# Router logits from gate·x plus (gate·up projection)·inner, and a new order of the work around them

**Profile.** How to read it: one execution, slowest core, us unless ns; L and a number is a source line. 1 busy time by engine, 2 the same in 40 slices (tenths; PEclk the granted TensorE clock), 3 DMA queues, 4 the chain that set the end, 5 groups by cost and what they waited for, 6 DMA issues and landing times.

```text
span 101.9 us, 2158 instructions
## 1 busy us (share of the span) xinstructions
PE 93.2 (91%) x747; PEld 83.8 (82%) x747; DVE 55.9 (55%) x143; ACT 53.6 (53%) x100; POOL 61.3 (60%) x84
## 2 busy tenths in 40 slices
PE   6999999998898899999999999999999999999800
PEld 2635778695588799999999999999999999999700
DVE  0047889999507778988757667553331133302390
ACT  5025699703678585576757484848386663210000
POOL 6998600005777787787778787877777772360000
PEclk9999999999999999999999999999999999999999
DMA  2999999983522123811110212233331111003822
GB/s 65 290 423 431 418 431 415 333 291 134 58 65 53 41 53 54 334 56 52 32 52 28 51 42 50 44 52 52 52 59 51 51 51 35 26 27 100 334 105 103
DMA packets 4460, 13.75 MB, mean 135 GB/s; under 512 B 1073, under 2 KB 1202, under 8 KB 3682
## 3 DMA queue, kind: packets, MB, share of 16 engines
q1 hardware_dynamic: 2514, 9.86, 25.7%
q0 software_dynamic: 1504, 3.13, 13.2%
q10 hardware_dynamic: 432, 0.62, 1.8%
HBM read 11.04 MB, written 2.57 MB: 134 GB/s over the span
## 4 chain that ended last, share of the span: by engine, by line
PE 68%; DVE 15%; DMA 9%; issue 3%; POOL 1%; ACT 1%; POOLq 0%; DVEq 0%
PE py L856 18%; PE gu L838 13%; PE gu L827 8%; PE gu L828 8%; PE gu L829 8%; DMA xg<-table,src_idx 3%; DMA late<-y_rows 3%; DVE base L669 3%; PE px L808 3%; PE gu L684 3%; DMA y_rows<-late,dst_idx 2%; PE gu L680 2%; DVE hot_slot L573 1%; PE gu L690 1%; PE py L703 1%
## 5 line engine op out<-in xcount | busy, mean ns | idle before, releaser
L320 POOL DMA_INDIRECT xg<-table,src_idx x23 | 25.4, 1105 | 18.5 <-DVE src_idx L588 11.8
L328 POOL DMA_INDIRECT y_rows<-late,dst_idx x23 | 25.3, 1101 | 9.9 <-issue 5.8
L629 DVE TENSOR_TENSOR h<-silu,gu 128x512 f32<-128x512 f32 x23 | 15.6, 686 | 22.6 <-PE gu L838 13.9
L856 PE MATMUL py<-w_raw,h 128*128 x184 | 23.1, 276 | 0.0
L856 PEld LDWEIGHTS py<-w_raw,h 128*128 128x128 f32 x184 | 21.7, 192 | 0.2 <-issue 0.2
L827 PE MATMUL gu<-xh,w_hi 128*128 128x256 f32 x64 | 18.7, 293 | 0.5 <-issue 0.4
L829 PE MATMUL gu<-xh,w_lo 128*128 128x256 f32 x64 | 18.1, 283 | 0.0
L828 PE MATMUL gu<-xl,w_hi 128*128 128x256 f32 x64 | 18.1, 283 | 0.0
L412 ACT ACTIVATE silu<-gu 128x512 f32<-128x512 f32 x23 | 13.7, 595 | 6.4 <-PE gu L829 3.2
L419 ACT ACTIVATE late<-py,slot_gate 128x128 f32<-128x128 f32 x23 | 8.4, 367 | 12.6 <-PE py L856 11.3
L838 PE MATMUL gu<-xs,wide 128*128 128x128 f32 x112 | 13.9, 278 | 0.7 <-ACT xs L408 0.7
(11 more groups left out here) (142 smaller groups left out, 117.8 us busy)
## 6 DMA issues: line engine op xcount, KB each, us to landing
w_raw<-in_w SPq DMA_DIRECT2D x6, 1024.0 KB, 9.9
table<-xr SPq DMA_DIRECT2D x2, 264.0 KB
wide<-in_x_cols SPq DMA_DIRECT2D x1, 512.0 KB, 4.2
ws_raw<-in_ws SPq DMA_DIRECT2D x1, 512.0 KB, 4.9
base<-in_x_rows SPq DMA_DIRECT2D x1, 512.0 KB, 3.9
late<-y_rows SPq DMA_DIRECT2D x2, 256.0 KB, 3.7
late<-y_rows ACTq DMA_DIRECT2D x2, 256.0 KB, 4.0
out<-base SPq DMA_DIRECT2D x2, 256.0 KB, 2.0
```

The lines of the kernel that those rows point to most:

```text
L320: nc.gpsimd.indirect_dma_start(out=xg[:, u], out_offset=None, in_=table, in_offset=bass.IndirectOffsetOnAxis(ap=src_idx[:, u:u + 1], axis= ...
L328: nc.gpsimd.indirect_dma_start(out=y_rows, out_offset=bass.IndirectOffsetOnAxis(ap=dst_idx[:, u:u + 1], axis=0), in_=yb[:, u], in_offset=None,
L629: tt(h[:, i % 2, F * half:F * half + F], silu[:, n % 2], gu[:, 2 + n % 2], ALU.mult).then_inc(mix_done, 1)
L856: ins = mm(py[:, m % 2, 0:D], h[:, i % 2, stride * c + P * k:stride * c + P * k + P], w2_raw[:, bass.ds(e, 1), P * c:P * c + P].rearrange( ...
```

**Timings so far.**

| what | us |
|---|---|
| time, median of 3 runs (lowest, highest) | 103.27 (103.06, 103.72) |
| the profiled execution's own time | 103.74 |
| its span | 101.9 |
| PE busy (share of the span) | 93.2 (91%) |
| DVE busy | 55.9 (55%) |
| ACT busy | 53.6 (53%) |
| POOL busy | 61.3 (60%) |
| PE busy in 20 to 28 us | 7.03 of 8.00 |
| PE busy in 34 to 62 us and in 62 to 97 us | 27.51 of 28.00 and 34.45 of 35.00 |

**Task.**

```python
# cond: B=2, S=512, D=128, H=32, C=64
w_down = down_project[None] * (conditions @ down_gamma)[:, None] + (conditions @ down_beta)[:, None]
inner  = relu(einsum('bsd,bdh->bsh', x, w_down))
w_up   = up_project[None] * (conditions @ up_gamma)[:, None] + (conditions @ up_beta)[:, None]
x2     = einsum('bsh,bhd->bsd', inner, w_up) + x
# ffn: T=1024 tokens, E=8 experts, F=512, top 2
logits = x2 @ gate_W.T
top_v, top_i = top_k(softmax(logits), 2)
routed = sum over the chosen e of gate_e * ((silu(x2 @ w1_e) * (x2 @ w3_e)) @ w2_e)
shared = sum over n of (silu(x2 @ w1_s[n]) * (x2 @ w3_s[n])) @ w2_s[n] / 8
out    = x + 0.5 * shared + 0.5 * routed
```

**Change tried.**

- The logits are formed as gate·x plus (gate·w_up)·inner, accumulated in PSUM, so that they don't read x2T. The product gate·w_up needs the up projection with features on partitions: two small matmuls give its gamma and beta columns, VectorE copies them, ScalarE scales the transposed up projection (now loaded with the parameters).
- x2T of the second sequence is added after the experts are chosen (`x2_add(1)`), its low part is taken while the dispatch runs, and `x2_lo(0)` stands behind the choice too.
- TensorE's queue: the x_lo matmuls of phases 0 and 1 and the row transposes of the second sequence stand behind the place counts and wait for `x2_done` 4. Ahead of the dispatch stand the high and w_lo parts of phases 4 and 5 (before: all of phase 4, the high part of phase 5).
- The u half of phases 4 and 5 is copied to SBUF by ScalarE and multiplied by VectorE in a later tile (`first_mix(2)`), where VectorE read PSUM before. The high part of sequence 1 (`x2_hi(1)`) stands in ScalarE's queue between phases 0 and 1, and the row copies behind phase 1.
- The shared w2 is loaded early, the experts' w2 after the table is stored.

The diff, without the declarations of new tiles and semaphores and the host's layout of the parameters:

```diff
@@ -246,7 +251,7 @@
             sp.dma_start(ws13_raw[:], ws13).then_inc(ws13_in, 16)
             for e in range(0, E, 2):
                 sp.dma_start(w13_raw[:, e:e + 2], w13[:, e:e + 2]).then_inc(w13_in, 16)
-            sp.dma_start(w2_raw[:, 0:E // 2], w2[:, 0:E // 2]).then_inc(w2_in, 16)
+            sp.dma_start(ws2_raw[:], ws2).then_inc(ws2_in, 16)
             sp.wait_ge(consts, 1)
             sp.dma_start(table[0:1], zeros[:]).then_inc(stored, 16)
             sp.wait_ge(gates_done, TOPK)
@@ -254,9 +259,9 @@
                 sp.wait_ge(rows_done, b + 1)
                 sp.dma_start(table[1 + S * b:1 + S * b + S].rearrange("(p j) w -> p (j w)", j=TB),
                              xr[:, TB * b:TB * b + TB].rearrange("p j w -> p (j w)")).then_inc(stored, 16)
-            sp.dma_start(w2_raw[:, E // 2:], w2[:, E // 2:]).then_inc(w2_in, 16)
+            for e in range(0, E, 4):
+                sp.dma_start(w2_raw[:, e:e + 4], w2[:, e:e + 4]).then_inc(w2_in, 16)
             sp.wait_ge(y_out, 2)
-            sp.dma_start(ws2_raw[:], ws2).then_inc(ws2_in, 16)
             sp.dma_start(base[:].rearrange("p (b j) d -> p b (j d)", b=B), by_rows(x_rows)).then_inc(rows_in, 16)
             load_chosen(sp, 0)
             for b in range(B):
@@ -349,25 +354,30 @@
             activation = nc.scalar.activation
 
             act.dma_start(pr[:], params).then_inc(params_in, 16)
+            act.wait_ge(params_in, 16)
+            act.wait_ge(scaled, 2)
+            for b in range(B):
+                activation(up_cols[:, b], pr[:, AT_UP_COLS:AT_UP_COLS + H], ACT.Identity, scale=up_mods[:, 0, b:b + 1],
+                           bias=up_mods[:, 1, b:b + 1]).then_inc(up_cols_ready, 1)
             act.wait_ge(inner_done, 1)
             activation(inner, px[:, 0, 0:TG], ACT.Relu).then_inc(relu_done, 1)
             act.wait_ge(ws13_in, 16)
-            for part in range(2):
+
+            def shared_hi(part):
                 cols = slice(F * part, F * part + F)
                 activation(ws_hi[:, cols], ws13_raw[:, cols], ACT.Copy).then_inc(ws_hi_done, 1)
 
+            shared_hi(0)
+            shared_hi(1)
+            for b in range(B):
+                act.wait_ge(scored, b + 1)
+                activation(turned[:, P * b:P * b + P], (px[:, 1, 0:P], gu[:, 3, 0:P])[b], ACT.Copy).then_inc(scores_copied, 1)
+
             def x2_hi(b):
-                act.wait_ge(x2_done, b + 1)
+                act.wait_ge(x2_done, 2 * (b + 1))
                 activation(x2h[:, S * b:S * b + S], x2T[:, S * b:S * b + S], ACT.Copy).then_inc(x2h_done, 1)
 
-            def copy_scores(b):
-                act.wait_ge(scored, b + 1)
-                activation(turned[:, P * b:P * b + P], (px[:, 1, 0:P], py[:, 0, 0:P])[b], ACT.Copy).then_inc(scores_copied, 1)
-
             x2_hi(0)
-            copy_scores(0)
-            copy_scores(1)
-            x2_hi(1)
             act.wait_ge(below_done, 1)
             activation(exps[:], below[:, 0], ACT.Exp).then_inc(exps_done, 1)
 
@@ -377,7 +387,7 @@
 
             def shared_u(n):
                 act.wait_ge(u_done, n + 1)
-                activation(us[:, n], gu[:, 2 + n % 2], ACT.Copy).then_inc(u_copied, 1)
+                activation(us[:, n] if n < FC else us_next[:, n - FC], gu[:, 2 + n % 2], ACT.Copy).then_inc(u_copied, 1)
 
             def rows_out(b):
                 act.wait_ge(rows_turned, b + 1)
@@ -393,6 +403,8 @@
                 e = act.snap(reg, min_val=0, max_val=E - 1)
                 if RING <= t < BIG or t >= BIG + RING:
                     act.wait_ge(u_done, phases_through(STEP[t - RING]))
+                if t == BIG + 2:
+                    act.wait_ge(first_mixed, 3)
                 raw = w13_raw[:, bass.ds(e, 1)].rearrange("p e f -> p (e f)")
                 if t < BIG:
                     activation(w_hi[:, t % RING], raw, ACT.Copy).then_inc(w_hi_done, 1)
@@ -418,16 +430,19 @@
                     act.wait_ge(y_done, m + 1)
                     activation(yb[:, u], py[:, m % 2, 0:D], ACT.Copy, scale=slot_gate[:, u:u + 1]).then_inc(y_out, 1)
 
-            for n in range(2):
-                shared_silu(n)
-                shared_u(n)
+            shared_silu(0)
+            shared_u(0)
+            x2_hi(1)
+            shared_silu(1)
+            shared_u(1)
             rows_out(0)
             rows_out(1)
             for n in range(2, FC):
                 shared_silu(n)
                 shared_u(n)
-            shared_silu(4)
-            shared_silu(5)
+            for n in (FC, FC + 1):
+                shared_silu(n)
+                shared_u(n)
             act.wait_ge(experts_ready, 2)
             act.wait_ge(w13_in, 16 * E // 2)
             weights(0)
@@ -477,33 +492,42 @@
             dve.wait_ge(scaled, 1)
             tt(w_down[:], w_down[:], gu[:, 2:4, H:2 * H], ALU.add).then_inc(down_ready, 1)
             dve.wait_ge(mods_done, 2)
+            nc.vector.tensor_copy(up_mods[:], gu[:, 1, 0:2 * B].rearrange("p (m b) -> p m b", b=B)).then_inc(scaled, 1)
+            dve.wait_ge(mods_done, 3)
             tt(w_up[:], px[:, 1, 0:D], pr[:, AT_UP:AT_UP + D], ALU.mult).then_inc(scaled, 1)
-            dve.wait_ge(scaled, 2)
+            dve.wait_ge(scaled, 3)
             tt(w_up[:], w_up[:], px[:, 1, D:2 * D], ALU.add).then_inc(up_ready, 1)
+
+            dve.wait_ge(gate_up_done, 1)
+            nc.vector.tensor_copy(gate_up[:], gu[:, 2, 0:H]).then_inc(gate_up_ready, 1)
 
             def shared_lo(part):
                 cols = slice(F * part, F * part + F)
                 dve.wait_ge(ws_hi_done, part + 1)
                 tt(ws_lo[:, cols], ws13_raw[:, cols], ws_hi[:, cols].bitcast(F32), ALU.subtract).then_inc(ws_lo_done, 1)
 
-            shared_lo(0)
-            dve.wait_ge(x_in, 16)
-            for b, banks in ((0, py[:, 0:2, 0:TG]), (1, gu[:, 0:2, 0:TG])):
+            def x2_add(b):
                 dve.wait_ge(adapted, b + 1)
-                tt(x2T[:, S * b:S * b + S].rearrange("p (g s) -> p g s", g=2), banks,
-                   xT[:, S * b:S * b + S].rearrange("p (g s) -> p g s", g=2), ALU.add).then_inc(x2_done, 1)
-            shared_lo(1)
+                for half in range(2):
+                    cols = slice(S * b + TG * half, S * b + TG * half + TG)
+                    bank = ((py[:, 0], py[:, 1]), (py[:, 1], px[:, 1]))[b][half]
+                    tt(x2T[:, cols], bank[:, 0:TG], xT[:, cols], ALU.add).then_inc(x2_done, 1)
 
             def x2_lo(b):
                 dve.wait_ge(x2h_done, b + 1)
                 tt(x2l[:, S * b:S * b + S], x2T[:, S * b:S * b + S], x2h[:, S * b:S * b + S].bitcast(F32),
                    ALU.subtract).then_inc(x2l_done, 1)
-            x2_lo(0)
+
+            shared_lo(0)
+            shared_lo(1)
+            dve.wait_ge(x_in, 16)
+            x2_add(0)
 
             def first_mix(q):
-                c = slice(2 * q, 2 * q + 2)
+                b, c = q // 2, slice(2 * (q % 2), 2 * (q % 2) + 2)
                 dve.wait_ge(u_copied, 2 * q + 2)
-                stt(hs[:, 0, c], hs[:, 0, c], GATE_SHARED, us[:, c], ALU.mult, ALU.mult).then_inc(first_mixed, 1)
+                stt(hs[:, b, c], hs[:, b, c], GATE_SHARED, us[:, c] if b == 0 else us_next, ALU.mult, ALU.mult
+                    ).then_inc(first_mixed, 1)
 
             def second_mix(n):
                 c = n - FC
@@ -531,7 +555,8 @@
             second_chosen = did(tt(chosen[:, 1], cand[:], wide_e(best[:]), ALU.is_equal))
             after(second_chosen)
             tt(sel[:], chosen[:, 0], chosen[:, 1], ALU.add).then_inc(sel_done, 1)
-            x2_lo(1)
+            x2_lo(0)
+            x2_add(1)
 
             dve.wait_ge(exps_done, 1)
             totalled = did(reduce(total[:], exps[:], AX, ALU.add))
@@ -573,20 +598,20 @@
                 tt(hot_slot[:, :, n], in_unit[:, n].unsqueeze(1).to_broadcast([P, P, TT]), slot_iota[:, :, n],
                    ALU.is_equal).then_inc(hot_done, 1)
 
+            x2_lo(1)
+
+            dve.wait_ge(dispatched, 1)
+            arrived = px[:, 1, 0:2 * UT].rearrange("p (c t) -> p t c", c=2)
+            with nc.allow_low_precision(reason="sums of two whole numbers below 4096"):
+                after(did(reduce(pair_at[:], arrived, AX, ALU.add)))
+            ts(src_idx[:], pair_at[:], CHOICE - 1, None, ALU.bitwise_and).then_inc(src_ready, 1)
+            paired = did(reduce(pair_f[:], arrived, AX, ALU.add))
             after(did(tt(parts_x[:], count[:].unsqueeze(1).unsqueeze(1).to_broadcast([P, 3, E, E]), masks[:, 3:6],
                          ALU.bitwise_and)))
             after(did(reduce(sums_x[:], parts_x[:], AX, ALU.add)))
             at_known = did(stt(odd_at[:], sums_x[:, 2], 8.0, sums_x[:, 1], ALU.mult, ALU.subtract))
             passed_known = did(tt(passed[:], tile_base[:].unsqueeze(2).to_broadcast([P, TILES, E]),
                                   sums_x[:, 0].unsqueeze(1).to_broadcast([P, TILES, E]), ALU.is_ge))
-            second_mix(4)
-
```

(125 more changed lines are left out.)

**Outcome.** Change in run time: +4.6%.

The changed kernel took 108.69 us (median of 6 runs, 107.58 to 111.20) beside 103.31 us for the kernel before (6 runs, 103.06 to 103.76). The ratio is 1.0459, with a 95% interval of 1.0412 to 1.0506: 4.6% slower. The ratios leave out executions that were slower as a whole, the medians are over all; the profiled execution took 109.03 us.

What follows compares the result with a forecast made beforehand. The prediction took the routing chain (logits, choice, dispatch, first gather) to set the end, with TensorE nearly full afterwards; 2.1 us lost less 0.4 won back makes 1.7 us, so 104.9 us, range 103.5 to 106.0.

Steps and rivals of the forecast that it cites:

- the choice begins at about 11.1 us instead of 11.98: Head, VectorE: logits skip the up projection and the addition; GpSimd's constants, ready at 10.2, and the first addition stand ahead.
- ScalarE's first silu at 16.35 instead of 14.06: Shared phases: second addition done at about 15.5, then transposes (0.5) and x_lo matmuls delay ScalarE's first silu to about 16.35.
- the dispatch at 22.7 instead of 20.54: TensorE's queue: fourth u copy ends at 21.9, phase 5's four matmuls (1.09) follow, so dispatch loses 2.1 us.
- phase 5 wait for ScalarE's fourth u copy: Ahead of the dispatch: the copy, ending at 21.9 us, holds phase 5, whose four matmuls (1.09 us) precede the dispatch.
- TensorE's queue waits for the second addition: Ahead of transposes and x_lo matmuls: TensorE waits for VectorE's second addition, done at about 15.5 us.
- won back 0.4 us: After the dispatch: it ended at 22.24 but the mix held VectorE until 22.64; this 0.4 us is now gone.
- the sum is 1.7 us: Whole kernel: 2.1 us lost at the dispatch minus 0.4 us won back behind it gives 1.7 us.
- the later copies and loads fall in slack: Behind the dispatch: the later copies and loads fall in slack; no separate size given.

**Why the prediction was wrong.**

The main cause of the measured outcome (108.7 us where 104.9 was predicted): the new first instruction of ScalarE waited for two semaphores, and its table load waited with it, for VectorE's copy of the modulation columns, and ran at 5.93 to 7.21 us instead of at 1 us. TensorE stood idle for 1.46 us, and its clock then was granted at 0.50 until 15 us. With one of the two waits removed, and nothing else, the load ran at 1.15 us, the kernel took 105.9 us and its span fell by 3.1 of the 5.3 us lost. The other 2.2 us came with the new order of the queues.

The clock differs from one execution to the next. Of the ten executions with the late load and TensorE's gap left open, one took less than 107 us; of the 21 with the load early or the gap filled, 17 did. The mean granted clock was under 0.97 in four of the ten and in two of the 21. One of those two was traced: the clock fell to 0.50 behind 0.76 us in which TensorE waited for its inputs. So the gap makes a slow head likely, and isn't its only occasion.

- Predicted: the choice begins at about 11.1 us instead of 11.98. This is the step that failed: it began at 13.38. The prediction summed matmuls and small operations of the head, and put at nothing, without a reason, both the table load of the new ScalarE operation and the clock of an idle TensorE. With the table load out of the way the choice began at 10.81, so the reckoning of the work itself was right. With the load late but TensorE's gap filled by dummy matmuls it began at 11.33: in these traces the clock was 2.05 us of the 2.57 us between the late and the early load, the load's own delay 0.52.
- The Trainium skill, "ScalarE: Activation LUTs", section "What ACT_TABLE_LOAD costs", gives about 1283 ns for one load. The trace agrees: 1.28 us. The Trainium skill, "TensorE: Matmul & The Clock Gate", section "What's actually happening", says that the throttled state is the default one and that activity releases it. The trace agrees: 0.50 behind an idle stretch, and 1.00 again behind the dense matmuls of 9 to 15 us.
- Predicted: ScalarE's first silu at 16.35 instead of 14.06, the dispatch at 22.7 instead of 20.54. Nearly right in size, once the head is as it was assumed: with the table load early the silu started at 16.12 and the dispatch at 22.72. The wait was another one, though. The prediction let phase 5 wait for ScalarE's fourth u copy, with its four matmuls behind it. In the traces phase 4 waits for the third copy (it ended at 20.66), and the eight matmuls of both phases behind it reach to 22.72; the fourth copy ended at 21.63, just before TensorE came to phase 5 (21.74). That both ways give 22.7 is luck. In the changed kernel itself silu and dispatch came at 19.15 and 25.75. Of these 3.0 us at the dispatch, 2.57 are the later choice. The other 0.46 is the longer way from choice to dispatch (12.37 against 11.91): slow matmuls still stood ahead of the matmuls that count the places, which began 1.4 us behind the end of the choice (17.83 against 16.45), and only 0.4 us behind it with the early load (14.25 against 13.87).
- Predicted: TensorE's queue waits for the second addition. With the table load early it did, for 0.38 us. With the x_lo matmuls (high weight by low x) of the first two phases moved ahead of that wait and of the transposes behind it, the dispatch came 0.94 us earlier, and the time was 104.9 instead of 105.9 us, 0.6 us of which may be the chip's (the kernel before took 103.1 there, and 103.7 beside the 105.9). In the changed kernel itself TensorE was so late that it found the addition done and didn't wait.
- Predicted: won back 0.4 us, as VectorE no longer mixes when the dispatch ends. From the start of the dispatch to the end of the indices' write it was 2.44 us before (20.54 to 22.98) and 2.20 after (25.75 to 27.95): 0.2 us. The first gather gave that back: 3.89 us instead of 3.52.
- Predicted: the sum is 1.7 us. With the table load early the first expert tile was 2.16 us later than before, and the time 2.2 us longer. Of the 0.5 us by which the sum was short there, nearly all is the 0.4 us that was to be won back: from the dispatch to the first tile it took 7.71 us before and 7.69 with the early load. For the head the sum lacked 3.2 us.
- Predicted: the later copies and loads fall in slack. In the changed kernel they did: from the first expert tile to the end of the span it was 73.65 us before and 73.61 after. But the slack was nearly used up. With the table load early, the first tile waited last for VectorE's product of a shared phase, behind ScalarE's copies of the expert weights (done at 30.29 us), and the gathered rows were ready at 30.16. With the dispatch moved ahead of phases 4 and 5 there was none: the wait for the table's store and a longer gather (5.21 us) took back 2.2 of 2.5 us. With half of w2 loaded ahead of the store, instead of all of it behind, the gather took 3.5 us in the one trace there is.

**What to carry to other kernels.**

When a change gives an engine a new first instruction, look at what that instruction carries with it: a table load that waits can be late by its full length. On a chain of short matmuls an idle TensorE can cost more through its clock afterwards than through the gap, so such a gap is best filled or removed before the queues are judged. An instruction moved behind a wait moves everything that stands behind it in its queue; the matmuls of a phase that is not urgent don't belong ahead of the ones that the whole kernel waits for, unless what comes next (here the table's store and the gather) isn't ready either. And when a sum gives the right start, read in the trace which wait ended last: here it was the third copy and not the fourth.

**What the runs showed of the hardware.**

- The length of an idle stretch alone didn't tell whether the clock would fall. With the table load early TensorE waited 1.04 us for GpSimd's constants at about 9.2 to 10.3 us, and the clock stayed at 1.00; in the changed kernel it waited 1.46 us and the clock fell to 0.50. In an execution with the table load early and the dispatch moved forward it waited only 0.76 us, until 6.29 us, and the clock fell to 0.50 as well.
- The clock row doesn't show a slow start. In the kernel before and in the changed one it reads 1.00 over the first 6 us, but six 512-column matmuls from 0.99 us on took 2.74 us (under 0.5 us each), while three of them with the early table load took 0.81 us at 10.54. In the profiled execution with the dispatch moved forward (load late) a 512-column matmul at 9.93 us still took 0.55 us, where the one with the early load at 7.29 took 0.39. In the execution with half of w2 ahead of the store, which took 109.81 us, four 512-column matmuls at 16.41 us took 2.05 us, with the row at 1.00, where the same four took 1.17 us at 12.32 with the early load alone. So the length of a known matmul is the better witness of the clock there.
- The first gather took longer beside bulk loads. Issued 4.7 and 5.1 us behind the issue of the table's store, with 2 MB of weights loaded right behind the store, it took 5.2 and 5.3 us; with 1 MB (issued 4.7 us behind) 3.5 us; and with 2 MB, but issued only 6.5 us behind the store, 3.7 us. These are four traces, one each.
